# Three-layer block on one core: order of the first loads and of the setup work changed

**Trace summary.** How to read it: one execution, slowest core, us unless ns; L and a number is a source line. 1 busy time by engine, 2 the same in 40 slices (tenths; PEclk the granted TensorE clock), 3 DMA queues, 4 the chain that set the end, 5 groups by cost and what they waited for, 6 DMA issues and landing times. The chain is left out here.

```text
span 1057.3 us, 19580 instructions
## 1 busy us (share of the span) xinstructions
PE 983.2 (93%) x7286; PEld 869.6 (82%) x7286; DVE 752.6 (71%) x1639; ACT 387.4 (37%) x1138; POOL 350.0 (33%) x373
## 2 busy tenths in 40 slices
PE   6364799999999999999999999999999999999978
PEld 5344598897979798898989899898989899898968
DVE  3447496885959588695959789695969789694632
ACT  1043344343434434343443434343343434342310
POOL 0111224243332424333343424333243424332322
PEclk9998899999999999999999999999999999999999
DMA  9412000000000000000000000000000000000000
GB/s 358 181 52 90 2 21 2 26 2 27 1 17 11 2 26 2 26 2 27 2 2 26 1 27 2 27 2 27 2 1 27 1 28 1 12 2 7 1 7 6
DMA packets 13345, 28.65 MB, mean 27 GB/s; under 512 B 3424, under 2 KB 9760, under 8 KB 12576
## 3 DMA queue, kind: packets, MB, share of 16 engines
q1 hardware_dynamic: 13216, 26.94, 7.4%
HBM read 24.84 MB, written 2.10 MB: 25 GB/s over the span
## 5 line engine op out<-in xcount | busy, mean ns | idle before, releaser
L1062 POOL TENSOR_TENSOR hT<-gu,e_wT 128x512 f32<-128x512 f32 x96 | 132.5, 1380 | 272.2 <-DVE gu L1378 235.7
L756 PE MATMUL ps_g<-xnT,w_sb 128*128 128x128 f32 x1536 | 191.0, 278 | 0.0
L756 PEld LDWEIGHTS ps_g<-xnT,w_sb 128*128 128x128 f32 x1536 | 183.2, 193 | 8.4 <-issue 7.4
L767 PEld LDWEIGHTS ps_u<-xnT,v_sb 128*128 128x128 f32 x1536 | 181.9, 192 | 8.0 <-issue 7.2
L767 PE MATMUL ps_u<-xnT,v_sb 128*128 128x128 f32 x1536 | 187.3, 275 | 0.0
L778 PE MATMUL ps_y<-w_sb,hT 128*128 128x256 f32 x768 | 183.4, 382 | 1.6 <-POOL hT L1062 1.6
L778 PEld LDWEIGHTS ps_y<-w_sb,hT 128*128 128x128 f32 x768 | 138.4, 190 | 28.5 <-issue 11.6
L1201 DVE TENSOR_TENSOR q_rotary<-ps,c_sb 32x512 f32<-32x512 f32 (+1 forms) x192 | 133.2, 694 | 37.2 <-ACT qT L869 31.5
L1298 DVE SCALAR_TENSOR_TENSOR conv<-xpad,p_sb,conv 128x128 f32<-128x128 f32 x240 | 120.5, 535 | 2.6 <-ACT conv L921 1.4
L878 ACT ACTIVATE probs<-probs,neg_max 128x128 f32<-128x128 f32 x256 | 98.8, 393 | 26.1 <-DVE neg_max L1230 26.1
L975 ACT ACTIVATE g_th<-ps_g 128x512 f32<-128x512 f32 x96 | 57.2, 596 | 138.2 <-PE ps_g L756 138.2
(11 more groups left out here) (150 smaller groups left out, 1401.4 us busy)
## 6 DMA issues: line engine op xcount, KB each, us to landing
w_sb<-w SPq DMA_DIRECT2D x2, 3072.0 KB, 17.6
ctx_sb<-ctxT SPq DMA_DIRECT2D x16, 256.0 KB, 3.0
v_sb<-v SPq DMA_DIRECT2D x1, 3072.0 KB, 18.4
x_in<-xt SPq DMA_DIRECT2D x16, 128.0 KB, 3.2
x_res<-xt SPq DMA_DIRECT2D x16, 128.0 KB, 2.3
w_sb<-w_o SPq DMA_DIRECT2D x1, 2048.0 KB, 9.0
out<-x SPq DMA_DIRECT2D x16, 128.0 KB, 2.5
win_sb<-w_in SPq DMA_DIRECT2D x1, 1160.0 KB, 11.4
```

The lines of the kernel that those rows point to most:

```text
L756: ins = mm(ps_g[:, j * P:(j + 1) * P], w1_sb[:, c, g * GW + j * P:g * GW + (j + 1) * P], xnT[:, 2, c, :], start=(c == 0), stop=(c == DC - 1))
L767: ins = mm(ps_u[:, j * P:(j + 1) * P], v1_sb[:, c, g * GW + j * P:g * GW + (j + 1) * P], xnT[:, 2, c, :], start=(c == 0), stop=(c == DC - 1))
L1062: gp.tensor_tensor(hT[:, g % 2, :, :], gu[:, g % 2, :].rearrange("p (c n) -> p c n", c=GC), e_wT[:, t % 2, :].unsqueeze(1).to_broadcast([P ...
```

**Timings so far.**

| | before |
|---|---|
| median of 3 runs | 1057.67 us (1056.8 to 1058.78) |
| profiled execution | 1059.14 us, span 1057.3 us |
| TensorE busy | 983.2 us (93%) |
| VectorE busy | 752.6 us (71%) |
| ScalarE busy | 387.4 us (37%) |
| GpSimd busy | 350.0 us (33%) |
| mean granted TensorE clock | 0.989 |

**Reference program.**

```python
x = x + xattn(_layernorm(x), ctx_2048, itok_BxS_0_1023, W_kvc, W_dq, W_uq, W_qr, W_uk, W_kr, W_uv, W_o)
x = x + scan(_layernorm(x), W_in, conv_w, conv_b, dt_bias, A_log, D, norm_w, W_out)
x = x + moe(_layernorm(x), wg, w1, v1, w2)

# xattn: latent attention, 16 heads, rotary parts, a window of keys around a segment id
kv_c = kv @ W_kvc;  q_c = q @ W_dq
k_nope = kv_c @ W_uk;  v = kv_c @ W_uv;  k_rope = rope(kv_c @ W_kr)
good = (k_ids <= seg) & (k_ids >= seg - 8)
out = softmax(where(good, scores, -1e30)) @ v @ W_o
# scan: in-projection, conv of 4 taps, silu, a state-space scan with 8 heads, gate, norm, out-projection
# moe: 32 experts of 96, 8 chosen for each row: silu(x w1) * (x v1) @ w2
```

**Change tried.** The setup's loads are spread over the queues of SyncE and ScalarE, and x_in, the context and the constants of tile 0 go first. x_in and the context of tiles 1 and 2, which stood after the large weights, are moved up in SyncE's queue: tile 1's ahead of the scan and expert weights, tile 2's ahead of w1; the residual load is split off. The product of the query weights is made in two halves, one ahead of tile 0's keys and one ahead of its query projection, in other banks. The flag's test moves into tile 0's third query product, and each engine reads the flag when it first needs it. The copies of wvo_sb and the scaling of wout_sb go from VectorE to ScalarE.

```diff
         @block.sync
         def _(sp):
+            sp.dma_start(x_in[:], xt[bass.ts(0, P), :]).then_inc(s_x, 16)
+            sp.dma_start(ctx_sb[:].rearrange("p b c k -> p (b c k)"), ctxT[bass.ds(0, P), :]).then_inc(s_ctx, 16)
+            sp.dma_start(c_sb[:], consts).then_inc(s_const, 16)
             for dst, src in ((wuqT_st, w_uqT), (wukT_st, w_ukT)):
                 sp.dma_start(dst, src).then_inc(s_wquery, 16)
-            sp.dma_start(c_sb[:], consts).then_inc(s_const, 16)
-            sp.dma_start(p_sb[:], params).then_inc(s_const, 16)
-            sp.dma_start(seg_i[:], seg).then_inc(s_const, 16)
-            for dst, src in ((wq_sb[:, :, KVC:KVC + R], w_qr), (wkvcT_sb, w_kvcT), (wkr_sb[:], w_kr),
-                             (wk_sb[:, :, 0:KVC], w_kvc),
-                             (wdq_sb[:], w_dq)):
-                sp.dma_start(dst, src).then_inc(s_wsetup, 16)
+            sp.dma_start(p_sb[:], params).then_inc(s_param, 16)
+            sp.dma_start(wq_sb[:, :, KVC:KVC + R], w_qr).then_inc(s_wqr, 16)
+            sp.dma_start(x_res[:], xt[bass.ts(0, P), :]).then_inc(s_xres, 16)
...
-            load(0)
             sp.dma_start(wuvT_st, w_uvT).then_inc(s_wvalue, 16)
             sp.dma_start(wo_st, w_o).then_inc(s_wvalue, 16)
+            load_rows(1)
+            load_context(1)
             for dst, src in ((win_sb, w_in), (wout_sb, w_out), (wg_sb, wg)):
                 sp.dma_start(dst[:], src).then_inc(s_wscan, 16)
             for dst, src in ((v1_sb, v1), (w2_sb, w2)):
                 sp.dma_start(dst[:].rearrange("p c n -> p (c n)"), src).then_inc(s_wmoe, 16)
-            load(1)
+            load_rows(2)
+            load_context(2)
+            load_residual(1)
             sp.wait_ge(s_value_ev, NP_)
             sp.dma_start(w1_flat, w1).then_inc(s_wmoe, 16)
-            load(2)
-            load(3)
+            load_rows(3)
+            load_context(3)
+            load_residual(2)
+            load_residual(3)
...
         @block.tensor
-            pe.wait_ge(s_wquery, 32)
-            for hh in range(H):
-                ins = mm(ps[0:QC, hh // 8, (hh % 8) * KVC:(hh % 8 + 1) * KVC], wuqT_st[:, hh, :], wukT_st[:, hh, :],
-                         start=True, stop=True)
...
+            pe.wait_ge(s_wkr, 32)
             for c in range(DC):
                 ins = mm(ps[:, 2, c * R:(c + 1) * R], wkvcT_sb[:, c * P:(c + 1) * P], wkr_sb[:], start=True, stop=True)
...
+            def query_weights(half):
+                pe.wait_ge(s_wquery, 32)
+                for hh in range(8 * half, 8 * half + 8):
+                    ins = mm((ps_g, ps_u)[half][0:QC, (hh % 8) * KVC:(hh % 8 + 1) * KVC], wuqT_st[:, hh, :],
+                             wukT_st[:, hh, :], start=True, stop=True)
+                ins.then_inc(s_setup, 1)
...
             def kv(t):
                 reuse(pe, masked, t * NB)
+                if t == 0:
+                    query_weights(0)
+                    pe.wait_ge(s_wk, 16)
+                    pe.wait_ge(s_setup_kev, 1)
...
             def qc(t):
+                if t == 0:
+                    query_weights(1)
+                    pe.wait_ge(s_wsetup, 16)
...
             def wide(t):
+                if t == 0:
+                    flags["wide"] = read_flag(pe)
+                flag = flags["wide"]
...
         @block.scalar
+            act.dma_start(wkvcT_sb, w_kvcT).then_inc(s_wkr, 16)
+            act.dma_start(wkr_sb[:], w_kr).then_inc(s_wkr, 16)
+            act.dma_start(wk_sb[:, :, 0:KVC], w_kvc).then_inc(s_wk, 16)
+            act.dma_start(wdq_sb[:], w_dq).then_inc(s_wsetup, 16)
+            act.dma_start(seg_i[:], seg).then_inc(s_param, 16)
...
+            def value_copies(half):
+                for j in range(half * VB, (half + 1) * VB):
+                    act.wait_ge(s_value, j + 1)
+                    fn(wvo_sb[:, j, :], value_banks[j % VB][:, 0:D], ACT.Copy).then_inc(s_value_ev, 1)
             def exps(b, half):
                 def run(t):
+                    if t == 0 and b == 0 and half == 0:
+                        value_copies(0)
...
             def p_copy(b, half):
                 def run(t):
+                    if t == 0 and b == 0 and half == 0:
+                        value_copies(1)
...
             def z(t):
+                if t == 0:
+                    act.wait_ge(s_setup_misc, 4)
+                    act.wait_ge(s_wscan, 48)
+                    for c in range(XC):
+                        fn(wout_sb[:, c, :], wout_sb[:, c, :], ACT.Copy, scale=param("norm_w")[:, c:c + 1])\
+                            .then_inc(s_wout, 1)
```

More of the change, by code:

```diff
@@ L273, in build @@
             "x_res_loaded", "out_stored")]
+        s_wk = sem("key_weights_loaded")
+        s_wqr = sem("query_rope_weights_loaded")
+        s_table = sem("function_table_loaded")
+        s_param = sem("parameters_loaded")
+        s_wkr = sem("key_rope_weights_loaded")
+        s_setup_k = sem("key_rope_product")
+        s_setup_kev = sem("key_rope_copied")
         s_setup = sem("setup_products")
@@ L440, in _, with load_rows, load_context @@
         def _(sp):
+            sp.dma_start(x_in[:], xt[bass.ts(0, P), :]).then_inc(s_x, 16)
+            sp.dma_start(ctx_sb[:].rearrange("p b c k -> p (b c k)"), ctxT[bass.ds(0, P), :]).then_inc(s_ctx, 16)
+            sp.dma_start(c_sb[:], consts).then_inc(s_const, 16)
             for dst, src in ((wuqT_st, w_uqT), (wukT_st, w_ukT)):
                 sp.dma_start(dst, src).then_inc(s_wquery, 16)
-            sp.dma_start(c_sb[:], consts).then_inc(s_const, 16)
-            sp.dma_start(p_sb[:], params).then_inc(s_const, 16)
-            sp.dma_start(seg_i[:], seg).then_inc(s_const, 16)
-            for dst, src in ((wq_sb[:, :, KVC:KVC + R], w_qr), (wkvcT_sb, w_kvcT), (wkr_sb[:], w_kr),
-                             (wk_sb[:, :, 0:KVC], w_kvc),
-                             (wdq_sb[:], w_dq)):
-                sp.dma_start(dst, src).then_inc(s_wsetup, 16)
-            def load(t):
+            sp.dma_start(p_sb[:], params).then_inc(s_param, 16)
+            sp.dma_start(wq_sb[:, :, KVC:KVC + R], w_qr).then_inc(s_wqr, 16)
+            sp.dma_start(x_res[:], xt[bass.ts(0, P), :]).then_inc(s_xres, 16)
+            def load_rows(t):
                 reuse(sp, ln_out[0], t)
                 sp.dma_start(x_in[:], xt[bass.ts(t, P), :]).then_inc(s_x, 16)
+            def load_context(t):
                 reuse(sp, kv_done, t)
@@ L458, in load, with load_residual @@
                     .then_inc(s_ctx, 16)
+            def load_residual(t):
                 reuse(sp, x1_ready, t)
@@ L473, in _ @@
                 sp.dma_start(dst[:].rearrange("p c n -> p (c n)"), src).then_inc(s_wmoe, 16)
-            load(1)
+            load_rows(2)
+            load_context(2)
+            load_residual(1)
             sp.wait_ge(s_value_ev, NP_)
             sp.dma_start(w1_flat, w1).then_inc(s_wmoe, 16)
-            load(2)
-            load(3)
+            load_rows(3)
+            load_context(3)
+            load_residual(2)
+            load_residual(3)
             for n in range(4, T):
                 store(n - 4)
-                load(n)
+                load_rows(n)
+                load_context(n)
+                load_residual(n)
             for n in range(T - 4, T):
@@ L489, in _, with wide_test @@
             mm = nc.tensor.matmul
-            pe.wait_ge(s_wquery, 32)
-            for hh in range(H):
-                ins = mm(ps[0:QC, hh // 8, (hh % 8) * KVC:(hh % 8 + 1) * KVC], wuqT_st[:, hh, :], wukT_st[:, hh, :],
-                         start=True, stop=True)
-                if hh % 8 == 7:
-                    ins.then_inc(s_setup, 1)
-            pe.wait_ge(s_wsetup, 16 * 5)
+            pe.wait_ge(s_wkr, 32)
             for c in range(DC):
                 ins = mm(ps[:, 2, c * R:(c + 1) * R], wkvcT_sb[:, c * P:(c + 1) * P], wkr_sb[:], start=True, stop=True)
[L500 to L506, removed]
+            ins.then_inc(s_setup_k, 1)
+            pe.wait_ge(s_const, 16)
+            flags = {}
+            def query_weights(half):
[4 more added lines that the diff above has]
+                ins.then_inc(s_setup, 1)
+            def wide_test():
+                pe.wait_ge(seg_step, 2)
+                mm(ps_t[0:1, 0:1], seg_out[:, 1:2], const("one"), start=True, stop=True).then_inc(flag_sum, 1)
             def wide(t):
+                if t == 0:
+                    flags["wide"] = read_flag(pe)
+                flag = flags["wide"]
                 with pe.If(flag > 0):
@@ L586, in run @@
                 def run(t):
+                    if t == 0 and n == 2:
+                        wide_test()
                     if n == 0:
+                        if t == 0:
+                            pe.wait_ge(s_setup_ev, 2)
+                            pe.wait_ge(s_wqr, 16)
                         reuse(pe, o_copied, t * NB)
@@ L603, in value_products @@
                 pe.wait_ge(s_wvalue, 32)
```

(68 more changed lines are left out.)

**Predicted.** TensorE bounds the body, but the change acts on the start, where TensorE waits for VectorE and VectorE for loads. 10.4 + 5.6 + 0.8 + 1.8 - 1.8, about 17 us, gave 1040.8 us, range 1036 to 1046.

**After the run.** Run time went down by 1.3%.

| | before | after |
|---|---|---|
| median of 4 runs each | 1058.22 us (1056.8 to 1061.27) | 1045.2 us (1044.6 to 1046.27) |
| profiled execution | 1059.14 us, span 1057.3 us | 1044.6 us, span 1042.8 us |
| mean granted TensorE clock | 0.989 | 0.975 |

The ratio of the runs is 0.9874, with a 95% interval of 0.9851 to 0.9898: 13.0 us faster by the medians. The span of the profiled execution fell by 14.5 us.

The account below looks back on a forecast made before the run.

Parts of the forecast that it names:

- VectorE's waits of 10.4 and 5.6 us for x_in: Ahead of the row statistics of the second and third tiles: VectorE's idle times of 10.4 and 5.6 us should vanish.
- tile 1's x_in: Load at the start: estimated from array sizes and 364 GB/s to land near 19 us, before VectorE asks near 28.
- Both waits were to pass to the end nearly whole: Each wait ends in a tile's scores and the pipeline fills serially, so the end gains about 15.9 us.
- The setup was to be shorter: At the very start: half the query product goes before the keys, the other half follows; net 0.5 to 1 us gained.
- query weights near 9.3 us and keys near 12: At the very start: query weights land near 9.3 instead of 6.46 us, keys start near 12 instead of 14.73.
- A warmer clock: Scores after the two gaps, 3.75 and 3.39 us against about 2.05 elsewhere, might give back 1 to 2 us.
- The costs set against it: ScalarE's copies, its scaling of wout and reading the flag in mid-stream, together 1.8 us taken off the gain.
- ScalarE's copies of wvo_sb: Copies on ScalarE, counted as a cost of about 0.3 us.
- its scaling of wout_sb: Scaling of wout on ScalarE, counted as a cost of about 0.5 us.
- reading the flag in the middle of the stream: Flag reading in the middle of the stream, counted as a cost of about 1 us.

**Why the prediction was right, and which term was not.**

**The main cause is the early loads of the rows of tiles 1 and 2.** The prediction said that VectorE's waits of 10.4 and 5.6 us for x_in, which stood in the queue behind the weights, would vanish. They did, though tile 1's x_in landed near 22.1 us and not 19. With the early loads alone the kernel took 1042.6 us, 16.5 us less than before; with all the rest of the change but late loads both waits were back (13.7 and 5.7 us) and it took 1064.3 us, 5.2 us more than before. The context of both tiles was moved with the rows and not tested alone; no engine waits for it in the trace before. The full change took 1045.2 us, inside the predicted 1036 to 1046 us, 0.8 us from its upper end and 4.4 us above the likeliest value of 1040.8.

**Both waits were to pass to the end nearly whole, about 15.9 us.** True for the first as far as the rows go: statistics 12.0 us earlier, the scores 11.8 us earlier. The second came out smaller: the statistics of tile 2 were 5.5 us further ahead than the sums of the residual just before them (15.9 against 10.4 us), the scores behind them 3.9 us (14.2 against 10.4). With tile 2's loads alone put back behind w1 the kernel took 1049.5 us, 3 to 5 us more than with the full change.

**The setup was to be shorter by 0.5 to 1 us, from query weights near 9.3 us and keys near 12.** The query weights were later, their product started at 11.31 us, and the keys started at 13.89 instead of 14.73 us, 0.8 us earlier. At first the setup gained more than that: tile 0's scores start 1.7 us earlier than with the early loads alone (33.36 against 35.06), and the probability transposes 2.1 us earlier (48.44 against 50.52). But nothing of that is left when tile 0's residual sum is made: 63.65 us against 63.57.

**A warmer clock was to return 1 to 2 us: this is the step that failed.** The prediction took it that fewer gaps mean a faster TensorE. The first scores behind the two remaining gaps stayed at 3.75 and 3.65 us (3.75 and 3.39 before), and matmuls that had run at the higher level now ran at the lower. Three of them in the trace before, and then the same three after (tile 0's attention, tile 1's first query product, tile 0's scan projection):

```profile
64.75 1.94 PE L645 MATMUL ps<-pT,k_sb 128*64 128x512 f32 x8
69.39 1.13 PE L596 MATMUL ps<-qcT,wq_sb 96*128 96x128 f32 x8 [2.69 <-issue]
81.01 1.95 PE L679 MATMUL ps<-xnT,win_sb 128*128 128x128 f32 x16
```
```profile
52.18 2.88 PE L675 MATMUL ps<-pT,k_sb 128*64 128x512 f32 x8
57.36 1.90 PE L625 MATMUL ps<-qcT,wq_sb 96*128 96x128 f32 x8 [2.31 <-issue]
72.48 2.96 PE L709 MATMUL ps<-xnT,win_sb 128*128 128x128 f32 x16
```

These three alone lost 2.7 us; 1.7 us came back later, when tile 1's attention output took 3.62 us instead of 5.31. The granted clock from 45 to 75 us is 0.72, between the levels of 1.2 and 2.4 GHz (0.5 and 1.0). The 0.94 of the kernel before is too high: its trace has no clock record ahead of 50.6 us, and the scores at 45.18 us ran at half pace; about 0.85 is an estimate from that. The Trainium skill, "TensorE: Matmul & The Clock Gate", Part 1, says that the throttled state is the default and that activity releases it. Here the trace agrees: the scores at 33.36 us, behind 5.26 us without a matmul, run at a granted clock of 0.50, and from 250 to 350 us, where TensorE is busy 98.57 of 100 us, it is 1.00. With 11 extra matmuls in the gaps, whose results nobody reads, these scores took 2.02 us and tile 0's output came 6.8 us earlier. So the clock was a real term, and its sign was wrong in the rows compared. Why the clock is lower with the new setup (0.72 from 45 to 75 us) than with the early loads alone (0.83) was not isolated.

**The costs set against it, 1.8 us, do not show where the prediction put them.** It had 0.3 us for ScalarE's copies of wvo_sb, 0.5 for its scaling of wout_sb and 1 for reading the flag in the middle of the stream; no row gives these sizes. The copies and the scaling cost nothing that shows: the copies of the turned probabilities, right behind those of wvo_sb, keep the lead of 12.7 us that their matmuls have over before (62.24 to 49.56), and the lead of the scan's sums, 13.9 us, is that of the keys ahead of them (14.0). The pause ahead of tile 1's first query product, where TensorE now reads the flag, is 2.31 us. With the early loads alone it is 1.60 us and in the kernel before 2.69 us, and neither reads the flag there: a cost of the reading is not shown.

**What the prediction did not see** is that the rest of the change costs time as a whole: 2.6 us on top of the early loads (1045.2 against 1042.6 us) and 5.2 us without them (1064.3 against the 1059.1 us of the kernel before beside it). The rows account for the first tile's share, against the early loads alone: 0.7 us more in the pause just named, 0.8 us for a colder query product (1.90 against 1.13) and 0.9 us for a colder attention output (4.55 against 3.62), together 2.4 us, enough for the lead of 2.1 us that was lost. From tile 0's residual sum (63.65 against 63.57) to its output (170.90 against 169.90) another 0.9 us goes, with a further query product at 1.91 us against 1.06. That is nearly all of the 1.1 us between the two profiled executions; the rest of the 2.6 us by the medians is not accounted for. None of these was undone in a run of its own.

**It also did not see the pauses in the body.** From the third tile on TensorE stops for 0.5 to 1.9 us at a tile's first query product or up to eight matmuls later, in seven tiles before and eight after. They hardly account for the body, from tile 0's output to the last one, which was 1.5 us longer after: the eighth stop lies in a tile that took 60.45 us instead of 59.84, and 1.0 us lies between the last two outputs. The stops stand at the branch around the wide path, code for segment ids outside the narrow window, which never runs here. With that path left out of the changed kernel the pauses were gone, every tile took about 59.5 us until the pipeline drains, and the kernel took 1024.9 us; by the traces tile 0's output came 5.7 us earlier and the body took 859.3 us instead of 869.3. The Trainium skill, "Runtime: NRT & Kernel Launch", section "Instruction fetch mechanics", says that a taken branch whose target is not in the fetched pages stalls for a fetch. Here the trace agrees as far as it goes: a 16 KB packet on an instruction queue starts 2.2 to 2.7 us ahead of the end of each pause of the changed kernel, and such packets come in the later tiles too, where TensorE does not stop. In the last three pauses 1, 5 and 8 matmuls behind the branch still run before the stop, so it may be that in later tiles they outlast the fetch. That is argued from the traces; no run showed the fetch itself as the cause.

**What to carry to other kernels.**

A small load that the next tile needs must not stand in a queue behind megabytes of weights that are needed later: look for an engine that waits on a small DMA, and compare its time from issue to landing with its usual one. When several such moves come in one change, time the parts alone: here one part gave 16.5 us and the others cost about 3 to 5 us, which the total hides. In a stretch where TensorE starts and stops, do not count on a warmer clock from fewer gaps; read the granted clock by stretch before and after, and check it against the durations of like matmuls: the trace before showed full clock where scores ran at half pace.

**What the runs showed of the hardware.**

- A path that never runs can cost time: with the wide path, the branch around it and the flag's reading left out, the kernel fell from 1045.2 to 1024.9 us. In the body the cost lies in the first tiles, at 60.2 to 61.4 us each; from the tile that ends at 656 us on they take 59.5 us with and without it.
- The pauses at that branch depend on TensorE's program and not on the timing: three kernels with the same program for TensorE, whose loads differ and whose times are 1045.2, 1049.5 and 1064.3 us, stop at the same matmuls. With only 11 more matmuls in the first tiles the pauses last until 902.5 us instead of 537, and the body is 14.3 us longer (883.6 against 869.3 us).
- After each of the nine pauses of the changed kernel TensorE goes on 1.2 to 1.6 us behind the end of a 16 KB packet on an instruction queue.
- Work that nobody reads can shorten a start: 11 extra matmuls held the granted clock at 1.00 from 30 to 75 us, where it was 0.77 and 0.72, and moved tile 0's output from 170.9 to 164.1 us.
